# A graph network step on one core: eight rounds instead of six, with set-up and one-hots divided anew among the engines

### What does this kernel compute?

```python
# h_V: x [6250,128]; h_E: edge_attr [200000,256]; src_idx: [200000]
m = relu(h_E @ W1_w.T + W1_b)
m = relu(m @ W2_w.T + W2_b)
m = m @ W3_w.T + W3_b
dh = segment_sum(m, src_idx, 6250) / 30.0
h = layernorm(h_V + dh, ln1_g, ln1_b)
dh2 = relu(h @ d1_w.T + d1_b) @ d2_w.T + d2_b
r = layernorm(h + dh2, ln2_g, ln2_b)
out = layernorm(x + r)
```

### What was edited?

- The rounds are (16, 40, 65, 75, 70, 50, 40, 35) and not (32, 55, 75, 85, 80, 64): 1182 pages and not 1082.
- The last round but one, 130 pages, is summed at 3.6 pages an iteration up to the tail (90 pages), and its other 40 open the tail, ahead of the 120 of the last round, four pages an iteration.
- In the tail ScalarE, VectorE and GpSimd make every third page's one-hot each; from the fourth round on VectorE makes every fourth one ahead of the tail.
- `zeros`, `edge_rows`, `eps` and `mean_var` are cleared by GpSimd, `node_sums` by ScalarE.
- VectorE's additions of an iteration stand between its other work; x + be2 is made in 13 parts during a late round; `x` and the node weights are loaded earlier.
- Layer 1 of block 0 stands in the middle of the first histogram's counts; the page slots of round 0 are worked out two or three iterations later.

```diff
-ROUNDS = (32, 55, 75, 85, 80, 64)
+ROUNDS = (16, 40, 65, 75, 70, 50, 40, 35)
...
+DVE_HELPS_FROM = 3
+FULL_PACE = 3.6
+BE2_FROM = FIRST[-4] + 20
...
-def by_vector(q):
-    return q >= FIRST_PAGE[LAST] and q % 3 != 0
+def maker(q):
+    if q >= FIRST_PAGE[LAST]:
+        return (BY_ACT, BY_DVE, BY_POOL)[q % 3]
+    return BY_DVE if page_round(q) >= DVE_HELPS_FROM and q % 4 == 3 else BY_ACT
...
-PAGES_AT = merged(*(spread(range(FIRST_PAGE[r], FIRST_PAGE[r + 1]), FIRST[r + 1] + SETTLE,
-                           min(FIRST[r + 2] + SETTLE, TAIL)) for r in range(LAST)))
-ITERATIONS = TAIL + -(-ROUND_PAGES[LAST] // TAIL_PAGES) + 1
-PAGES_AT.update(spread(range(FIRST_PAGE[LAST], PAGES), TAIL, ITERATIONS - 1))
+PAGES_AT = merged(*(spread(range(FIRST_PAGE[r], FIRST_PAGE[r + 1]), FIRST[r + 1] + SETTLE, FIRST[r + 2] + SETTLE)
+                    for r in range(LAST - 1)))
+BEFORE_TAIL = int((TAIL - FIRST[LAST] - SETTLE) * FULL_PACE) // 2 * 2
+PAGES_AT.update(spread(range(FIRST_PAGE[LAST - 1], FIRST_PAGE[LAST - 1] + BEFORE_TAIL), FIRST[LAST] + SETTLE, TAIL))
+PAGES_AT.update({TAIL + k: list(range(q, min(q + TAIL_PAGES, PAGES)))
+                 for k, q in enumerate(range(FIRST_PAGE[LAST - 1] + BEFORE_TAIL, PAGES, TAIL_PAGES))})
+ITERATIONS = max(PAGES_AT) + 2
...
# sync
-            x_from = BLOCKS - 2 * X_DMAS - SLOTS
+            x_from = FIRST[LAST - 2]
...
# gpsimd
-            nc.gpsimd.memset(node_sums[:], 0.0).then_inc(sums_zeroed, 1)
+            nc.gpsimd.memset(zeros[:], 0.0).then_inc(zeros_made, 1)
+            nc.gpsimd.memset(rows_sb[:, :, :, SUMMED:], 0.0).then_inc(rows_set, 1)
+            nc.gpsimd.memset(rows_sb[:, :, :, COUNT:COUNT + 1], 1.0).then_inc(rows_set, 1)
...
             for b in range(BLOCKS):
                 scatter(b)
+            def make_hot_place(q):
+                used(pool, page_ready, q)
+                until(pool, page_summed, q - PLACE_SLOTS + 1)
+                for t in range(PAGE_TILES):
+                    op = nc.gpsimd.tensor_scalar(hot_place[q % PLACE_SLOTS][:, t, :], minus_iota[:],
+                                                 page_in[q % PAGE_SLOTS][:, t, PLACE:PLACE + 1], None, ALU.is_equal)
+                op.then_inc(places_by_pool, 1)
+            for q in range(FIRST_PAGE[LAST], PAGES):
+                if maker(q) == BY_POOL:
+                    make_hot_place(q)
...
# scalar
+            nc.scalar.mul(node_sums[:], one[:, 0:1].unsqueeze(2).to_broadcast([P, CPP, SUMMED]), 0.0).then_inc(sums_zeroed, 1)
...
# vector
-            nc.vector.memset(zeros[:], 0.0).then_inc(zeros_made, 1)
-            for k in range(ROW_SLOTS):
-                then(nc.vector.memset(edge_rows[k][:], 0.0))
-                nc.vector.memset(edge_rows[k][:, :, COUNT:COUNT + 1], 1.0).then_inc(rows_set, 1)
...
-                for q in PAGES_AT.get(i - 1, []):
+                adds = list(PAGES_AT.get(i - 1, []))
+                for q in adds[:1]:
+                    add_page(q)
+                if 0 <= i + RANK_LEAD + 1 < BLOCKS:
+                    make_hot(i + RANK_LEAD + 1)
+                for q in adds[1:2]:
+                    add_page(q)
+                hots = [q for q in PAGES_AT.get(i + PLACE_LEAD, []) if maker(q) == BY_DVE]
+                for q in hots[:1]:
+                    make_hot_place(q)
+                for q in adds[2:3]:
+                    add_page(q)
+                if 0 <= i + RANK_LEAD - 1 < BLOCKS:
+                    find_place(i + RANK_LEAD - 1)
+                for q in adds[3:]:
                     add_page(q)
                 if 0 <= i + RANK_LEAD - 1 < BLOCKS:
                     choose_dest(i + RANK_LEAD - 1)
...
+                if 0 <= i - BE2_FROM < GROUPS:
+                    add_be2(i - BE2_FROM)
...
-            dve.wait_ge(x_all_in, 16 * X_DMAS)
-            nc.vector.tensor_tensor(xb[:], x_sb[:], BE2.unsqueeze(1).to_broadcast([P, CPP, H]), ALU.add).then_inc(xb_ready, 1)
```

More of the change, by code:

```diff
@@ L95, in round_of, with made @@
     return next(r for r in range(len(ROUNDS)) if block < FIRST[r + 1])
-def by_vector(q):
-    return q >= FIRST_PAGE[LAST] and q % 3 != 0
+BY_ACT, BY_DVE, BY_POOL = range(3)
+def maker(q):
+    if q >= FIRST_PAGE[LAST]:
+        return (BY_ACT, BY_DVE, BY_POOL)[q % 3]
+    return BY_DVE if page_round(q) >= DVE_HELPS_FROM and q % 4 == 3 else BY_ACT
+def made(by, q):
+    return sum(maker(n) == by for n in range(q))
 def page_round(q):
@@ L253, in build @@
         h1 = [sb(f"h1_{k}", [P, BLOCK]) for k in range(2)]
-        edge_rows = [sb(f"edge_rows{k}", [P, TPB, ROW]) for k in range(ROW_SLOTS)]
+        rows_sb = sb("rows_sb", [P, ROW_SLOTS, TPB, ROW])
+        edge_rows = [rows_sb[:, k] for k in range(ROW_SLOTS)]
         hot = [sb(f"hot{k}", [P, TPB, BUCKETS], BF16) for k in range(HOT_SLOTS)]
@@ L345, in build @@
         places_by_dve = sem("places_by_dve")
+        places_by_pool = sem("places_by_pool")
         page_summed = sem("page_summed")
@@ L467, in _ @@
                     load_page(q)
-                if i == x_from - 2:
+                if i == x_from - 8:
                     load_node_weights()
@@ L495, in _ @@
                                     pattern=[[1, P]], channel_multiplier=-1).then_inc(consts_made, 1)
-            nc.gpsimd.memset(node_sums[:], 0.0).then_inc(sums_zeroed, 1)
+            nc.gpsimd.memset(zeros[:], 0.0).then_inc(zeros_made, 1)
+            nc.gpsimd.memset(rows_sb[:, :, :, SUMMED:], 0.0).then_inc(rows_set, 1)
+            nc.gpsimd.memset(rows_sb[:, :, :, COUNT:COUNT + 1], 1.0).then_inc(rows_set, 1)
+            nc.gpsimd.memset(eps[:], EPS).then_inc(eps_made, 1)
+            for q in range(2):
+                nc.gpsimd.memset(mean_var[q][:], 1.0).then_inc(eps_made, 1)
+            pool.wait_ge(rows_set, 2)
             def scatter(b):
@@ L517, in _ @@
             pool.wait_ge(row_made, 1)
-            pool.wait_ge(xb_ready, 1)
+            pool.wait_ge(xb_ready, GROUPS)
             for s in steps(GROUPS, 2, HB):
@@ L533, in make_hot_place @@
             def make_hot_place(q):
-                n = sum(not by_vector(earlier) for earlier in range(q))
+                n = made(BY_ACT, q)
                 k = n % 2
@@ L549, in _ @@
             nc.scalar.activation(first_root[:], eps[:], ACT.Sqrt)
+            act.wait_ge(dve_consts, DVE_CONSTS)
+            nc.scalar.mul(node_sums[:], one[:, 0:1].unsqueeze(2).to_broadcast([P, CPP, SUMMED]), 0.0).then_inc(sums_zeroed, 1)
             act.wait_ge(weights_in, 16 * WEIGHTS)
-            act.wait_ge(dve_consts, DVE_CONSTS)
             for i in range(-2, ITERATIONS):
@@ L555, in _ @@
                 for q in PAGES_AT.get(i + PLACE_LEAD, []):
-                    if not by_vector(q):
+                    if maker(q) == BY_ACT:
                         make_hot_place(q)
@@ L663, in sum_page @@
                 used(pe, page_ready, q)
[L664 to L667, removed]
+                until(pe, (places_by_act, places_by_dve, places_by_pool)[maker(q)], made(maker(q), q + 1))
                 until(pe, page_added, (q // 2 - 1) * 2)
@@ L675, in _ @@
             pe.wait_ge(consts_made, POOL_CONSTS)
-            for b in range(FIRST[1]):
+            for b in range(FIRST[1] // 2):
                 count_buckets(b)
             pe.wait_ge(weights_in, 16 * WEIGHTS)
+            layer1(0)
+            for b in range(FIRST[1] // 2, FIRST[1]):
+                count_buckets(b)
             for i in range(-RANK_LEAD, ITERATIONS):
-                if 0 <= i + 2 < BLOCKS:
+                if 1 <= i + 2 < BLOCKS:
                     layer1(i + 2)
@@ L684, in _ @@
                 for r in range(len(ROUNDS)):
-                    if i == max(FIRST[r] - RANK_LEAD - 1, -RANK_LEAD):
+                    if i == max(FIRST[r] - RANK_LEAD - 1, -2):
                         turn_slots(r)
@@ L821, in lay_out, with find_slots @@
                                              bucket_start[:].unsqueeze(1).to_broadcast([P, TPB, BUCKETS]), ALU.add))
+            def find_slots(r):
                 nc.vector.tensor_tensor(bucket_ends[r][:, 0:BUCKETS], bucket_start[0:1], in_bucket[0:1],
@@ L846, in make_hot, with find_place @@
                 bucket_hot(hot[b % HOT_SLOTS], b).then_inc(hot_made, 1)
-            def choose_dest(b):
+            def find_place(b):
                 until(dve, ranked, b + 1)
@@ L854, in choose_dest @@
                 nc.vector.tensor_tensor(next_place[(b + 1) % 2][:], tile_counts, now[:], ALU.add).then_inc(next_place_made, 1)
+            def choose_dest(b):
                 until(dve, placed_made, b + 1)
@@ L892, in _, with make_bias, add_be2 @@
             lay_out(0)
-            nc.vector.memset(zeros[:], 0.0).then_inc(zeros_made, 1)
-            for k in range(ROW_SLOTS):
-                then(nc.vector.memset(edge_rows[k][:], 0.0))
-                nc.vector.memset(edge_rows[k][:, :, COUNT:COUNT + 1], 1.0).then_inc(rows_set, 1)
[L898 to L903, removed]
+            def make_bias():
```

(31 more changed lines are left out.)

### What does the profiler show before the change?

The page is one execution under the profiler, slowest core; times in us unless marked ns, Lnnn a source line. Parts: engine busy times, 40 slices in busy tenths (PEclk is TensorE's granted clock), DMA queues, the critical chain, the costliest instruction groups (busy, mean ns, idle before and its releaser), DMA issues.

```text
span 2344.8 us, 45573 instructions
## 1 busy us (share of the span) xinstructions
PE 1928.5 (82%) x10947; PEld 1401.7 (60%) x10947; DVE 1426.2 (61%) x5071; ACT 1431.4 (61%) x3535; POOL 1581.2 (67%) x1612
## 2 busy tenths in 40 slices
PE   6777788888888878888888888888898798867796
PEld 3444565565566555665656666656666576656575
DVE  8554565565566565565555656655655566567895
ACT  1111456555655556666665676767678798945497
POOL 3777777777777777777777777777777676700043
PEclk9898899999999999999999999999999999989899
DMA  5666787677777777777786887878788899767100
GB/s 172 206 192 195 212 246 240 213 236 230 239 233 227 236 220 236 225 231 236 234 244 205 251 253 241 243 239 255 229 264 253 240 283 305 246 183 191 46 24 36
DMA packets 309364, 509.48 MB, mean 217 GB/s; under 512 B 53808, under 2 KB 231088, under 8 KB 309104
## 3 DMA queue, kind: packets, MB, share of 16 engines
q1 hardware_dynamic: 259056, 400.78, 58.9%
q0 software_dynamic: 50048, 105.80, 12.8%
HBM read 356.71 MB, written 149.66 MB: 216 GB/s over the span
## 4 chain that ended last, share of the span: by engine, by line
POOL 26%; DMA 21%; issue 19%; PE 19%; DVE 12%; DVEq 2%; ACT 1%; POOLq 0%; SPq 0%; ACTq 0%
POOL bucket_rows L503 26%; DMA bucket_rows<-edge_rows,dest 21%; PE sum_ps L670 6%; PE h_ps L643 5%; PE h_ps L652 2%; DVE hot L784 2%; DVE node_sums L890 2%; DVE edge_rows L908 2%; PE h_ps L739 2%; DVE places_sb L872 1%; PE h_ps L730 1%; DVEq L883 1%; PE hist_ps L629 1%; DVE edge_rows L866 1%; DVE chosen L857 1%
## 5 line engine op out<-in xcount | busy, mean ns | idle before, releaser
L503 POOL DMA_INDIRECT bucket_rows<-edge_rows,dest x1564 | 1528.4, 977 | 520.4 <-issue 409.6
L643 PE MATMUL h_ps<-edge_in,weights_sb 128*128 128x512 f32 x1564 | 771.0, 616 | 0.0
L670 PE MATMUL sum_ps<-pages_sb,places_sb 128*128 128x130 f32 x4328 | 664.8, 290 | 94.2 <-DVE node_sums L890 92.9
L530 ACT ACTIVATE h<-h_ps,weights_sb 128x512 f32<-128x512 f32 x391 | 267.5, 684 | 745.9 <-PE h_ps L643 743.9
L670 PEld LDWEIGHTS sum_ps<-pages_sb,places_sb 128*128 128x128 f32 x4328 | 584.9, 200 | 191.2 <-issue 187.0
L541 ACT ACTIVATE apart_sq<-iota_p,pages_sb 128x128 f32<-128x128 f32 x1926 | 654.8, 388 | 63.2 <-PE sum_ps L670 47.0
L545 ACT ACTIVATE places_sb<-apart_sq,one 128x256 f32<-128x256 f32 x963 | 489.2, 508 | 31.3
L890 DVE TENSOR_TENSOR node_sums<-node_sums,sum_ps 128x130 f32 x1082 | 311.6, 288 | 318.1 <-PE sum_ps L670 204.7
L652 PE MATMUL h_ps<-weights_sb,h 128*128 128x128 f32 x3128 | 456.2, 293 | 32.2 <-DVE edge_rows L908 31.4
L861 DVE TENSOR_REDUCE dest<-chosen 128x4 int32<-128x196 f32 x391 | 139.7, 357 | 543.6 <-DMA bucket_rows<-edge_rows,dest 538.0
L652 PEld LDWEIGHTS h_ps<-weights_sb,h 128*128 128x128 f32 x3128 | 418.8, 208 | 43.5 <-issue 38.3
(11 more groups left out here) (102 smaller groups left out, 891.0 us busy)
## 6 DMA issues: line engine op xcount, KB each, us to landing
edge_in<-edges_t SPq DMA_DIRECT2D x391, 512.0 KB
pages_sb<-bucket_rows SPq DMA_DIRECT2D x1082, 132.0 KB
bucket_rows<-zeros SPq DMA_DIRECT2D x300, 132.0 KB
bucket_rows<-edge_rows,dest POOLq DMA_INDIRECT x1564
x_sb<-x SPq DMA_DIRECT2D x6, 512.0 KB
out<-places_sb SPq DMA_DIRECT2D x7, 256.0 KB, 2.0
out<-normed SPq DMA_DIRECT2D x6, 256.0 KB, 2.1
src_sb<-src_cols SPq DMA_DIRECT2D x1, 718.0 KB, 8.3
```

The costliest lines, as they stand in the source:

```text
L503: pool.indirect_dma_start(buffers[round_of(b)], bass.IndirectOffsetOnAxis(ap=dest[b % ROW_SLOTS][:, t:t + 1], axis=0), edge_rows[b % ROW_S ...
L530: nc.scalar.activation(h1[b % 2][:], h1_ps[b % 2][:], ACT.Relu, bias=b1_sb[:, 0:1]).then_inc(h1_ready, 1)
L643: mm = nc.tensor.matmul(h1_ps[b % 2][:], w1_sb[:, k, :], edge_in[b % SLOTS][:, k, :], start=(k == 0), stop=(k == KC - 1))
L670: mm = nc.tensor.matmul(page_ps(q), hot_place[q % PLACE_SLOTS][:, t, :], page_in[q % PAGE_SLOTS][:, t, 0:SUMMED], start=(t == 0), stop=(t ...
```

### How fast was the old version?

| | before |
|---|---|
| median of three runs | 2346.05 us (2343.2 to 2346.49) |
| profiled execution, its span | 2346.61 us, 2344.8 us |
| busy share: TensorE, VectorE, ScalarE, GpSimd | 82%, 61%, 61%, 67% |
| scatters (L503) | 1564, 977 ns each |
| page matmuls (L670), 2060 to 2180 us | x647, 88.7 us, 289 ns each |
| their idle time there, released by VectorE's additions (L890) | 43.4 us |
| additions (L890), same stretch | x162, 289 ns each |
| one-hots by VectorE (L872), same stretch | x221, 281 ns each |
| GpSimd, one 128x512 addition (L514) | 1289 ns |

### Did it help?

The kernel now needs 2.6% less time.

The changed kernel takes 2283.56 us (median, 2282.0 to 2288.1) against 2344.62 us for the kernel before, run beside it: ratio 0.9744, 95% interval 0.9725 to 0.9763, so 61 us less. The traced executions have spans of 2280.7 and 2344.8 us.

| us | to the first scatter | scatters | tail, to the last addition | node stage |
|---|---|---|---|---|
| before | 41.8 | 2015.4 | 138.0 | 149.7 |
| changed | 32.2 | 2006.4 | 96.3 | 145.9 |
| gained | 9.5 | 9.0 | 41.7 | 3.8 |

A forecast was written before the change was run, and what follows sets the result against it. GpSimd's scatter queue was taken to set the pace in mid-kernel. 2346 us less 9 (start), 57 (tail) and 7 (x + be2), plus 21 (longer dense stretch), gave 2294 us, range 2266 to 2320.

The forecast's parts named there:

- the tail: From the last scatter to the last page sum: 120 pages wait instead of 178, 0.65 us each, 78 us; about 57 us gained.
- x + be2: Ahead of the node stage: this 7.1 us instruction leaves the path, 7 us gained.
- the 40 older pages would fit into the gap: Start of the tail: 40 pages of the round before fill the gap in which TensorE idles for the last scatter.
- The page's own time: Tail, last round: 0.65 us a page expected against 0.77 before; TensorE's four matmuls take 0.55 us.
- GpSimd takes a third of the one-hots: Tail: one-hots split in thirds over VectorE, GpSimd and ScalarE, so they compete less with VectorE's additions; 0.65 us a page.
- The longer dense stretch: Scatters: about 3.8 pages a block over some 115 blocks instead of 54, 5.4 us a block; about 21 us lost.
- TensorE's load: Dense stretch: TensorE has nearly 5.1 us of work a block and cannot quite keep GpSimd's pace.
- The rival: Dense stretch: TensorE and VectorE, waiting on each other, need 5.9 us a block, 90 us lost; total 2352 us; slower given 0.05.
- The start: Chain ahead of the first scatter: shorter first histogram and clearing moved off VectorE; about 9 us gained.
- The histogram of half the length: Ahead of the first scatter: 16 of 32 counts, so 8.74 us becomes about 4.4.
- The clearing taken off VectorE: Ahead of the first scatter: VectorE's clearing between 23.46 and 28.08 us goes to idle engines, 4.6 us.

### Why was the prediction right in its sum and wrong in some of its steps?

The forecast was 2294 us (2266 to 2320), faster with 0.93. The measured time is 2283.56 us against 2344.62 before. Sign, range and the place of most of the gain held. That the sum came so near is in part luck: the tail and x + be2 together were forecast 18 us too good, the scatters 30 us too bad.

**The main cause of the gain is the tail**, from the last scatter to the last addition into the node sums: 138.0 us before, 96.3 us after, 41.7 of the 64.1 us between the two traced spans. It has three terms. Fewer pages wait for the last scatter, 120 and not 178: 58 x 0.74 = 43 us less. Each of the 120 takes 0.61 and not 0.74 us: 15 us less. But the 40 older pages that open the tail last until 22.6 us after the last scatter, where the pages of the last round began 6.5 us after it before: 16 us more. 43 + 15 - 16 = 42. With the six rounds of before and all the rest of the change the tail took 123.1 us, so the eight rounds account for 27 of the 42 us.

**The tail was forecast at 57 us gained; it gave 42.** The step that failed is that the 40 older pages would fit into the gap in which TensorE had been idle. At 0.84 us each they take 34 us, because three of four one-hots are ScalarE's, at 1.13 us each; ScalarE was busy 29.13 of 30 us there. With all of them on ScalarE the tail was 111.2 us and the kernel took 2298.8 us. The page's own time was foreseen at 0.65 and came to 0.61. The reason given for it, that GpSimd takes a third of the one-hots, was mostly wrong. Of the 0.13 us gained a page, 0.05 came with the rounds alone: with nothing but them and their page schedule put into the kernel before, a page of the last round took 0.69 us. With GpSimd's third given back to VectorE in the changed kernel the pages took 0.64 us. With VectorE's old order and GpSimd's third kept, the tail was 97.4 us. Either of the two, the third by GpSimd or the additions between other work, is nearly enough. What the forecast left out is the start from a standstill: TensorE had idled for 16 us in front of the last round's pages, its granted clock was 0.79 in the first 20 us and the first four pages took 3.81 us of it; behind the older pages it was 1.00, and they took 2.02 us.

**The longer dense stretch was forecast to lose 21 us; the scatter stage got 9 us shorter.** The forecast charged 115 blocks with 5.4 us each for 3.8 pages a block, read from the last stretch of the kernel before. Two things were wrong with that step. The price was too high even for the old order of work: with the eight rounds and their schedule alone put into the kernel before, a block took 5.26 us from 1400 to 1960 us, and the scatter stage 2025.4 us, 10 more than before. And the rest of the change took off another 19 us. The largest part of it shown is VectorE's new order. With the old one back in the changed kernel (the additions of page sums of an iteration in one group, the one-hots behind other work) the scatter stage took 2047.1 us and the kernel 2328.6 us; with the additions spread between the other work, 2006.4 and 2283.6. That is 41 us with VectorE making every fourth page's one-hots as well. Where ScalarE makes them all, the stage took 2025.4 us in the old order and 2007.3 in the new, 18 us apart (these two kernels differ in set-up and tail too). So in the old order the eight rounds cost the scatter stage 10 us, and 32 us once VectorE makes one-hots besides; in the new order neither costs anything against the kernel before. Why it helps is read from the waits, and no run takes it apart: GpSimd waited 50.9 us for VectorE's eviction of layer 2 in the old order and 0.3 in the new, from 1400 to 1960 us. TensorE's load was seen nearly rightly: forecast at 5.1 us a block, it was busy for 92% of the time, some 4.7 us of the 5.06 that GpSimd took for a block from 1600 to 1800 us (158 scatters in 200 us), so it fits under GpSimd's pace. The rival, that TensorE and VectorE wait for each other, was the right mechanism for a part of the change that the forecast had not priced; its 5.9 us a block was too much, as the old order with the one-hots on VectorE took 5.5.

Of the 9 us, 3 lie in the scatter instruction itself: all 1564 took 1525.6 us and not 1528.4. Its median fell from 967 to 958 ns, which alone would be 14 us, but more of them took longer. With GpSimd's one-hots taken out the median was back at 967 ns, the sum at 1532.0 us, the stage at 2014.8 us and the kernel at 2293.0 us, although those one-hots run only behind the last scatter. The cause is open.

**The start was forecast at 9 us gained and gave 9.5, in part from other sources than said.** The histogram of half the length was forecast at 4.4 us and is worth about that: with the eight rounds alone in the kernel before, its matmuls took 4.36 us and not 8.74, and the first scatter came 4.7 us earlier. The clearing taken off VectorE stood on the path for 4.6 us. Unforeseen are two more that pull against each other. VectorE's first instruction, which had ended only with GpSimd's clearing of the node sums (8.39 and 8.31 us), now ends at 3.2, as ScalarE does the clearing: 5.2 us less. And layer 1 of the first block now stands between the counts, with 3.1 us of idle VectorE; the rest of the difference was not traced. That the clearing held VectorE's instruction is shown by two more kernels: with the clearing on GpSimd and half the columns it took 5.73 us, with the clearing on ScalarE and all the columns 0.42 us. The Trainium skill, page SBUF — State Buffer, section Who interferes with whom, says that VectorE in a two-port mode and GpSimd shut each other out of the shared port for whole instructions; the times agree.

**x + be2, 7.1 us, was forecast in full and gave 3.8**, since the instruction had covered TensorE's first products of the node stage: VectorE now waits 2.1 and 0.4 us for them.

**Parts and whole.** The eight rounds alone took the kernel before from 2349.05 to 2338.79 us, 10 us less; all the rest without them to 2305.91 us, 43 us less. Together they bring 61 us, from 2344.62 to 2283.56, some 8 more than the two parts added up. So the two parts help each other only a little: on top of the rest the rounds take 27 us off the tail and add 7 us of scatters, and alone they take off 18 and add 10.

### What carries over to other kernels?

When engines with fixed orders hand work to each other in rings, try to spread a group of instructions that all wait for one producer between work that waits for others: here that was worth 18 to 41 us of the scatter stage. What a dense stretch costs must be priced for the new order, not read from the old one. Work moved ahead of a deadline to fill a gap has to be priced by its slowest maker and not by its consumer: here the filler was 34 us long, and the gap had been 16. And an instruction taken off the path gives only what no other engine had hidden behind it.

### What did the runs show of the hardware?

- GpSimd's clearing of 128 x 6760 float32 (2.58 to 8.31 us) and a VectorE instruction of 128 columns that began at 2.78 and ended at 8.39 us. On half the columns the latter took 5.73 us beside the clearing and 0.45 us without it, on all of them 0.42 us without it.
- The duration of an indirect scatter depends on something in GpSimd's program besides the scatter: 967 ns in four kernels without one-hots on GpSimd, 958 to 962 ns in four with them, though these run only behind the last scatter. These are medians; the means lie between 974 and 980 ns, with 975 in the changed kernel and 980 without the one-hots. Taking the one-hots out raised the median back from 958 to 967 ns, and putting the row buffers into one tile left it at 967. Why is open.
- A one-hot of 128 x 128 in float32 from 2060 to 2130 us in the changed kernel took GpSimd 607 ns (x74) and VectorE 303 ns (x74).
- TensorE's granted clock was 0.79 from 2060 to 2080 us in the kernel before, behind 15.99 us without a matmul, and 1.00 in the changed kernel, where page matmuls filled that gap. From 2060 to 2070 us it was 0.58 before, and the first 16 page matmuls behind the gap took 3.81 us against 2.02 in the changed kernel, so part of that stretch ran at the lower of the two levels (1.2 and 2.4 GHz).
